# A vision tower with product-key tables on one core: the order of TensorE's work in the even steps

**Profile.** The page is one execution under the profiler, slowest core; times in us unless marked ns, Lnnn a source line. Parts: engine busy times, 40 slices in busy tenths (PEclk is TensorE's granted clock), DMA queues, the critical chain, the costliest instruction groups (busy, mean ns, idle before and its releaser), DMA issues.

```text
span 3047.2 us, 61767 instructions
## 1 busy us (share of the span) xinstructions
PE 2759.1 (91%) x19952; PEld 2001.2 (66%) x20208; DVE 2508.5 (82%) x9865; ACT 2219.4 (73%) x5187; POOL 2173.3 (71%) x2052
## 2 busy tenths in 40 slices
PE   3788999999998899999998889999999888999998
PEld 2456667776666666776766666776666666677666
DVE  5988888888788888888888888888888888888832
ACT  1567777777777777777777777778777777777774
POOL 0777777776677777777767777776667777777770
PEclk7799999999999999999999999999999999999998
DMA  4111211111111111111111111111111111111110
GB/s 161 52 56 56 58 52 52 54 55 50 47 51 57 56 56 56 56 49 52 52 50 56 57 50 55 55 58 53 54 43 52 57 57 55 57 49 47 46 50 9
DMA packets 77896, 166.56 MB, mean 55 GB/s; under 512 B 39421, under 2 KB 39870, under 8 KB 76990
## 3 DMA queue, kind: packets, MB, share of 16 engines
q0 software_dynamic: 65536, 134.35, 15.4%
q1 hardware_dynamic: 12038, 28.24, 2.8%
HBM read 161.40 MB, written 1.05 MB: 53 GB/s over the span
## 4 chain that ended last, share of the span: by engine, by line
PE 45%; POOL 20%; ACT 13%; issue 11%; DVE 9%; DMA 2%; DVEq 0%; ACTq 0%; SPq 0%
POOL G L313 20%; PE psW L409 13%; PE psS L328 8%; PE psM L339 7%; ACT G L569 4%; PE psR L350 4%; PE psR L356 3%; ACT ew L547 3%; PE psS L333 2%; ACT pT L579 2%; PE psR L371 2%; DMA G<-table,idx 1%; ACT prob L644 1%; DVE G L727 1%; DVE big L871 1%
## 5 line engine op out<-in xcount | busy, mean ns | idle before, releaser
L313 POOL DMA_INDIRECT G<-table,idx x2048 | 2173.1, 1061 | 805.5 <-issue 656.9
L409 PE MATMUL psW<-tab,ew 128*128 128x128 f32 x8192 | 1124.9, 285 | 51.1 <-ACT kvn L669 48.2
L409 PEld LDWEIGHTS psW<-tab,ew 128*128 128x128 f32 x8192 | 1022.9, 197 | 104.7 <-ACT kvn L669 58.3
L569 ACT ACTIVATE G<-G,wgt 128x128 f32<-128x128 f32 x2048 | 639.7, 392 | 129.6 <-DMA G<-table,idx 126.4
L547 ACT ACTIVATE ew<-psR 128x1024 f32<-128x1024 f32 x512 | 495.7, 1021 | 110.6 <-PE psR L357 108.4
L717 DVE SCALAR_TENSOR_TENSOR ew<-psR,ew 128x1024 f32<-128x1024 f32 x256 | 312.5, 1221 | 170.4 <-PE psR L357 158.1
L938 DVE TENSOR_REDUCE col<-psS 128x1 f32<-128x256 f32 (+7 forms) x288 | 216.6, 752 | 171.7 <-PE psS L329 169.0
L328 PE MATMUL psS<-kT,qT 64*128 64x512 f32 (+3 forms) x768 | 298.3, 495 | 53.8 <-ACT pT L579 52.2
L556 ACT ACTIVATE over<-psR,shift 128x1024 bf16<-128x1024 f32 x256 | 284.3, 1110 | 69.6 <-PE psR L357 69.0
L350 PE MATMUL psR<-turned,sel 64*128 64x512 bf16 x1024 | 316.8, 388 | 9.9 <-DVE ew L717 8.1
L351 PE MATMUL psR<-turned,sel 64*128 64x512 bf16 x1024 | 317.1, 388 | 0.0
(11 more groups left out here) (132 smaller groups left out, 3863.4 us busy)
## 6 DMA issues: line engine op xcount, KB each, us to landing
G<-table,idx POOLq DMA_INDIRECT x2048, 2.5
xin<-x SPq DMA_DIRECT2D x32, 512.0 KB
tab<-dense SPq DMA_DIRECT2D x4, 2048.0 KB, 15.5
out<-y SPq DMA_DIRECT2D x32, 32.0 KB
tab<-w_tok SPq DMA_DIRECT2D x1, 576.0 KB
iota<-iota_d SPq DMA_DIRECT2D x1, 256.0 KB
iota<-iota_d SPq DMA_DIRECT2D x1, 224.0 KB
kT<-w_pk SPq DMA_DIRECT2D x1, 128.0 KB, 7.0
```

What stands on the lines that cost most here:

```text
L313: pool.indirect_dma_start(G[:, h % 2, k, :], None, table, bass.IndirectOffsetOnAxis(idx[:, t % 2, h, k:k + 1], 0),).then_inc(gathered[h], 16)
L409: last = pe.matmul(psW[:, 0:KV], ew[beta // 2 % EW][:, beta % 2, q * P:(q + 1) * P], tab[k][:, c, :], start=(c == 0), stop=(c == CHUNKS - 1))
L569: last = nc.scalar.mul(G[:, h % 2, k, :], G[:, h % 2, k, :], wgt[:, t % 2, h, k:k + 1])
```

**Old kernel.**

- time, median of 3 runs: 3044.49 us (3040.68 to 3048.09)
- profiled execution, time and span: 3049.04 us, 3047.2 us
- PE busy: 2759.1 us (91%)
- DVE busy: 2508.5 us (82%)
- ACT busy: 2219.4 us (73%)
- POOL busy: 2173.3 us (71%)
- granted TensorE clock, mean: 0.966

**Task.**

```python
h = tokens(x, W)                                   # [4, 1024, 64]
h = layernorm(h + attention(h, Wq, bq, Wk, bk, Wv, bv))
q  = (h @ Wq_ffn).reshape(b, n, 8, 64) * 64 ** -0.5
s, ind = product_keys(h)                           # top 16 of 64*64 entries per head, softmax
k = einsum('bnhk,bnhkd->bnhd', s, keys_table[ind])
v = einsum('bnhk,bnhkd->bnhd', s, values_table[ind])
a = softmax(causal(einsum('bihd,bjhd->bhij', q, k)))
h = layernorm(h + einsum('bhij,bjhd->bihd', a, v).reshape(b, n, 512) @ Wo)
```

**Change tried.** In odd steps nothing changes. In even steps the table product directly follows the key products; the scores, the turn of probabilities and the similarities of that step, which stood between the two, follow the table product.

```diff
@@ -454,8 +454,7 @@
                 if i % 2 == 0:
                     key_products(i // 2)
-                else:
-                    table_product(i - 2 * LAG)
+                table_product(i - 2 * LAG)
 
                 if i in ITEM:
                     t, h = ITEM[i]
@@ -480,9 +479,6 @@
                         last = pe.matmul(psS[:, n * 512:(n + 1) * 512], x1T[half, t % 2, :], msim[half, :], start=True, stop=True)
                     last.then_inc(s_full, 1)
-
-                if i % 2 == 0:
-                    table_product(i - 2 * LAG)
 
                 if i - MIXED in ITEM:
                     t, h = ITEM[i - MIXED]
```

**After the run.** Change in run time: +2.8%.

The changed kernel takes 3128.57 us (median of 4 runs, 3126.07 to 3131.04) against 3044.1 us before: a ratio of 1.0277, 95% interval 1.0259 to 1.0295. That is 84 us more, 2.6 us in each of the 32 tiles. The profiled execution's span is 3126.7 us, at a mean granted clock of 0.976 against 0.966, so the clock as a whole is not the reason.

The account below looks back on a forecast made before the run. TensorE, busy 91% of the span in longer tiles, has almost no slack, and its few gaps end on ScalarE; only waits can change. 3044.5 + 37 - 25 = 3056 us, within 3020 to 3085 us.

Parts of the forecast that it names:

- The change removes no work; only waits can change.: Whole kernel: TensorE keeps the same work, and one table product of about 0.93 us passes an even step's scores or turns.
- The gain at step 30: Step 30: table product fills about 0.9 us of the scores' 1.14 us wait for pT; 25 us saved over the kernel.
- strongest way to the other side: ScalarE not late enough at steps 12 and 20, only step 30's gain stays: about 3020 us; faster by over 0.2%: 0.28.
- The turn of step 12: Step 12: table product waits for the uncovered eviction of psW, with a late pT copy behind it, about 1 us.
- The 48.2 us that L409 already waits for kvn stay.: Table product (L409): its existing 48.2 us of waits for kvn remain after the change.
- The wait of 0.8 us at step 20: Step 20: table product, directly behind the key products, stands about 0.8 us for the eviction, delayed by step 18's later turn.
- +37 - 25: Whole kernel: 37 us of new waits less 25 us saved at step 30, added to 3044.5 us, gives 3056 us.
- the forecast 37 us: New waits: 1.5 to 1.8 us in each of some 16 long tiles, perhaps 0.8 in the other 16.

**Why the prediction was wrong.**

**The main cause.** The kernel became 84 us slower, 3128.6 us against 3044.1, because TensorE, busy 91% of the time, needs longer for the same matmuls in the new order, and because one turn moved behind a table product brings new waits. Two costs of similar size stand against one gain.

1. Scores and similarities, whose weights have 64 rows, now stand between operations of 128 rows, and TensorE loses time where 64 rows and 128 rows meet (the handover): by the traces 59 us at the scores and 14 us at the similarities, in which no engine is waited for. With only scores and similarities moved, the kernel took 3075.6 us, 31 us more (1.0101), the gain under 3 included.
2. With only the turns (the transposes of the probabilities) moved behind the table product it took 3082.4 us, 34 us more (1.0112); with the turn of step 12 left in its old place only 3058.2 us, 8 us more (1.0026).
3. The scores of step 30 gain: moved alone they gave 3030.5 us, 19 us less (0.9938).

That is 34 + 31 us. The remaining 19 us come only with both moves together. In the traces 12 us of it lie at steps 28 and 29, which either move alone shortens (by 18 and 15 us) and both together by only 21; the rest was not isolated.

**"The change removes no work; only waits can change."** This is the step that failed. TensorE's busy time rose by 75 us for the same matmuls, its idle time by 5. The rows were there to be read ahead of time: key products and scores are listed with 64 rows, table product, turns and mixes with 128, and in the old timeline scores start 0.21 us behind a key product where a table product starts 0.31 us behind it. The old order kept the operations of 64 rows together; the new one changes rows twice more in each such step, and from the last key product to the mix of step 10 it takes 3.38 us where it took 3.03. That the rows do it was shown by scores contracted over 128 rows (the scores of two heads added, for time alone): there this stretch takes 3.12 us in the old order and 3.07 in the new, and the gap between the orders is about 60 us instead of 84. The handovers at the scores are thus worth about 25 us of the 84 in the end, less than the 59 us that the traces sum to; how much of the others reaches the end was not measured. The prediction had no term for any of it.

The Trainium skill, page "TensorEngine Tiling (Array Packing)", section Key Properties, says that a change of the tiling mode drains TensorE. If going between 64 and 128 rows is such a change, the traces agree in direction: it costs 0.3 to 0.5 us for a block of scores put between two of 128 rows. They show the lost time and not a drain.

**The gain at step 30, forecast as 25 us.** Right: the wait of the scores for the copy to pT fell from 52.2 to 25.1 us, and the move alone gave 19 us. The forecast "strongest way to the other side", 3020 us with only this gain left, was not the kernel's outcome; the move alone came within some 10 us of it.

**The turn of step 12, forecast as about 1 us in a long tile.** The mechanism was right and the size too small. Four things follow from one another at the place looked at: the table product stands 0.72 us for the eviction, ScalarE idles 1.65 us for the turn, the transposes of step 14 stand 1.41 us for ScalarE's key copy instead of 0.76, and a stretch of 4 us runs at a granted clock of 0.57. With only the turns moved, steps 12 to 15 took 1.4 us longer per tile in the mean and up to 3.0 at one place in the batch.

**"The 48.2 us that L409 already waits for kvn stay."** L409 is the table product, and kvn takes the eviction of psW. Only the sum did, at 49.1 us. The table product of step 12 now waits 20.3 us for the eviction where it waited 1.6, as the prediction meant; those of steps 4 and 28 wait 29.2 us where they waited 46.9. The prediction had nothing for that relief.

**The wait of 0.8 us at step 20.** It did not come where it was put. The table product of step 20 stood for the eviction 0.09 us at a time (28 times) in the changed kernel and never with only the turns moved. ScalarE was late as forecast, but the first to meet it were the transposes just ahead of step 20's key products, for 0.33 us in each of 16 tiles. With all turns but step 12's moved, steps 16 to 19 took 0.6 to 0.7 us longer in the two longest kinds of tile, and less in every shorter one. So the cause was near, the place was wrong and the wait was under half its size.

**The sum.** In place of +37 - 25 the runs give +34 for the turns, +31 for scores and similarities with the gain inside, and 19 for the two together. That the forecast 37 us lies close to the 34 measured is in part luck: with only the turns moved steps 12 to 15 cost 44 us and steps 18 and 19 11, and steps 28 and 29 gave 18 back. The miss of 72 us lies in the handovers, which had no term, and in what appears only with both moves.

**What to carry to other kernels.**

When matmuls change places on a busy TensorE, list the rows of each neighbour's weights before and after. Instructions of 64 rows that stood together and now stand between ones of 128 cost time with every semaphore long satisfied, 0.35 us here for a block of scores. Then move only what fills a wait: in this kernel the scores of step 30 moved alone gained 19 us, and all the moves together lost 84. And where an operation is moved behind one that may wait, follow what its consumer's queue does next, since the same delay can be paid again at a later meeting of the two engines. Last, sort a wait's total by the step in which it falls: 48.2 and 49.1 us looked like no change and were a new wait of 20 us and a relief of 18.

**What the runs showed of the hardware.**

- The handover between weights of 64 and of 128 rows: with nothing to wait for, a table product (128 rows) starts 0.31 us behind the last key product (64 rows), scores of 64 rows 0.21 us; scores of 64 rows start 1.09 us behind the start of a table product, scores of 128 rows 1.00 us (1506.20 to 1507.20).
- Contracting the scores over all 128 rows did not lengthen them (1.72 to 1.82 us for 1024 columns against 1.81 to 1.91 with 64 rows), and in the old order that kernel was 0.36% faster (0.9964, 0.9947 to 0.998).
- A stretch of 4 us in which TensorE was busy 2.41 us was followed by one at a granted clock of 0.57, with key products of 0.63 us instead of 0.38. The mean clock over the kernel did not show it: it was higher after the change (0.976) than before (0.966).
